# Normed rows of key batches 2 to 7 turned as fp16 halves by DMA transposes and completed by VectorE, in place of float32 transposes on TensorE

### What does this kernel compute?

```python
def softmax_kernel(data, P, is_query):
    dn = data.shape[-1] ** (-0.25)
    ratio = P.shape[0] ** (-0.5)
    dd = jnp.einsum('bhnd,md->bhnm', dn * data, P)
    diag = (jnp.sum(data * data, axis=-1) * 0.5 * dn * dn)[..., None]
    mx = jnp.max(dd, axis=-1, keepdims=True) if is_query else jnp.max(dd)
    return ratio * (jnp.exp(dd - diag - mx) + EPS)

h = _layernorm(x, axis=-1) * (1 + ca) + sa          # x: 8 x 512 x 256
q, k, v = (proj(W) for W in (Wq, Wk, Wv))           # h @ W, 16 heads of 64
qp = softmax_kernel(q, P, is_query=True)
kp = softmax_kernel(k, P, is_query=False)
D_inv = 1.0 / jnp.einsum('bhnm,bhm->bhn', qp, kp.sum(axis=-2))
ctx = jnp.einsum('bhnm,bhne->bhme', kp, v)
out = jnp.einsum('bhme,bhnm,bhn->bhne', ctx, qp, D_inv)
x = x + ga * (out.transpose(0, 2, 1, 3).reshape(b, n, H * DH) @ Wo + bo)
# then: second norm, feed-forward with experts, gated residual
```

### Which lines change?

For batches 2 to 7 the normed rows are cast to the high fp16 half (`xhat_hi`) directly behind the norm, GpSimd subtracts the low half, and SyncE issues one DMA transpose for each half, 128 by 1024 fp16, into the two `qexp` buffers, which the key stage does not use otherwise. ScalarE reads the turned high half and writes `h_f` = high x scale + shift in float32 (`key_h_start`), VectorE adds low x scale (`key_h_complete`), ScalarE copies the sum to the high half of `hT` and takes the token sums (`key_h_hi`), and GpSimd subtracts as before (`key_h_lower`). The eight transposes on TensorE and the four ScalarE copies from PSUM fall away in those batches; batches 0 and 1 and the second norm keep them. `xhat2` has a third buffer, and the loop over batches 1 to 6 has two rounds of three passes.

```diff
--- before.py
+++ after.py
@@ -121,7 +121,7 @@
 
         x_in = sb("x_in", [P, TC, D])
         xhat = sb("xhat", [P, TC, D])
-        xhat2 = [sb(f"xhat2{i}", [P, 2, TC, D], F16) for i in range(2)]
+        xhat2 = [sb(f"xhat2{i}", [P, 2, TC, D], F16) for i in range(3)]
         stats = sb("stats", [P, TC, 6])
         meanvar = sb("meanvar", [P, TC, 2])
         var_eps = sb("var_eps", [P, TC])
@@ -165,6 +165,7 @@
         wk_flat = wk_s[:, :, :, :].rearrange("p s c n -> p (s c n)").bitcast(F32)
         relu0 = [wk_flat[:, T * i:T * (i + 1)] for i in range(2)]
         sum_f = [wk_flat[:, T * (2 + i):T * (3 + i)] for i in range(2)]
+        x_turned = [qexp[i][:, :, :].rearrange("p a b -> p (a b)").bitcast(F16).rearrange("p (j c t) -> p j c t", j=TC, c=DC) for i in range(2)]
         h2T = xhat2[0][:, :, :, :].rearrange("p s a b -> p s (a b)").rearrange("p s (c t) -> p s c t", c=DC)
         z_s = sb("z_s", [ZR, T], F16)
         x_rest = x_in
@@ -235,6 +236,9 @@
         s_xh = sem("xhat_hi")
         s_xl = sem("xhat_lo")
         s_modc = sem("mod_current")
+        s_xth = sem("xhat_hi_turned")
+        s_xtl = sem("xhat_lo_turned")
+        s_hs = sem("h_float_complete")
         s_tr = sem("hT_mm")
         s_hh = sem("hT_hi")
         s_hT = sem("hT_ready")
@@ -382,9 +386,20 @@
             sp.dma_start(wv_s[:, :, :], wv.rearrange("(c p) n -> p c n", p=P)).then_inc(s_wv, 16)
             sp.dma_start(wo_s[:, :, :], wo.rearrange("(c p) n -> p c n", p=P)).then_inc(s_wv, 16)
             sp.dma_start(bo_s[:, :], bo.rearrange("(a n) -> a n", a=1).to_broadcast([B, D])).then_inc(s_wv, 16)
-            with sp.Fori(2, B) as b:
-                sp.wait_ge(s_xhat, b)
-                sp.dma_start(x_in[:, :, :], xv[b]).then_inc(s_x, 16)
+
+            def turn_x(n, part, ready, turned, free, count):
+                sp.wait_ge(ready, n + 1)
+                at_least(sp, free, count)
+                sp.dma_start_transpose(x_turned[part][:, :, :, :].rearrange("p j c t -> p (j c) t"),
+                                       xhat2[n % 3][:, part, :, :].rearrange("p j d -> p (j d)")).then_inc(turned, 16)
+
+            for n in range(1, B):
+                if n < LAST:
+                    sp.wait_ge(s_xhat, n + 1)
+                    sp.dma_start(x_in[:, :, :], xv[n + 1]).then_inc(s_x, 16)
+                if n > 1:
+                    turn_x(n, HI, s_xh, s_xth, s_hh, 4 * n - 2 if n > 2 else 0)
+                    turn_x(n, LO, s_xl, s_xtl, s_hs, 2 * (n - 2))
 
             def turn_hi(b, p):
                 if p == 0:
@@ -497,6 +512,10 @@
                 pool.wait_ge(s_hh, 4 * n + 2 * c + 2)
                 lower(dst[LO][c], h_f[:, c, :], dst[HI][c]).then_inc(s_hT, 1)
 
+            def key_h_lower(n, c):
+                pool.wait_ge(s_hh, 4 * n + 3 + c)
+                lower(hT[:, n, LO, c, :], h_f[:, c, :], hT[:, n, HI, c, :]).then_inc(s_hT, 1)
+
             def x_lower(n, par):
                 pool.wait_ge(s_xh, n + 1)
                 lower(xhat2[par][:, LO, :, :], xhat[:, :, :], xhat2[par][:, HI, :, :]).then_inc(s_xl, 1)
@@ -517,15 +536,15 @@
             def keys(b, par, has_u, has_next):
                 if has_u:
                     key_lower(b - 1, 0)
-                    x_lower(b, par)
                     key_lower(b - 1, 1)
                     key_lower(b - 1, 2)
                     if has_next:
                         ln_power(b + 1)
                     key_lower(b - 1, 3)
                     if has_next:
+                        x_lower(b + 1, (par + 1) % 3)
                         for c in range(DC):
-                            h_lower(b + 1, c, hT_of(b + 1))
+                            key_h_lower(b + 1, c)
                 else:
                     ln_power(b + 1)
                     pool.wait_ge(s_xhat, b + 2)
@@ -537,13 +556,15 @@
                         if k == 3:
                             h_lower(b + 1, 0, hT_of(b + 1))
                             h_lower(b + 1, 1, hT_of(b + 1))
+                    x_lower(b + 1, 1)
 
             ln_power(0)
             x_lower(0, 0)
             keys(0, 0, False, True)
-            with pool.Fori(0, B // 2 - 1) as h:
-                keys(2 * h + 1, 1, True, True)
-                keys(2 * h + 2, 0, True, True)
+            with pool.Fori(0, LAST // 3) as h:
+                keys(3 * h + 1, 1, True, True)
+                keys(3 * h + 2, 2, True, True)
+                keys(3 * h + 3, 0, True, True)
             keys(LAST, 1, True, False)
 
             h2 = [[h2T[:, s, c, :] for c in range(DC)] for s in range(2)]
@@ -819,11 +840,11 @@
                         pe.wait_ge(p_gate, 1)
                     key_product(s, b, wkp_s, bank[KS_BANKS[s % 4]]).then_inc(s_kdd, 1)
                     if has_u and s >= 4:
-                        features(b - 1, 1 - par, s - 4)
-                    if has_next and s == 4:
+                        features(b - 1, (par + 2) % 3, s - 4)
+                    if not has_u and s == 4:
                         pe.wait_ge(s_xhat, b + 2)
                         transpose_x(0, bank[KM_BANK])
-                    if has_next and s == 5:
+                    if not has_u and s == 5:
                         pe.wait_ge(s_hh, 4 * (b + 1) + 2)
                         transpose_x(1, bank[KM_BANK])
                 max_row(b)
@@ -833,16 +854,15 @@
                     mod_columns((6, 7, 8, 9), KM_BANK)
                     gate_rows()
                 if has_u:
-                    if has_next:
-                        pe.wait_ge(s_hh, 4 * (b + 1) + 4)
-                    sums(b - 1, 1 - par, KM_BANK)
+                    sums(b - 1, (par + 2) % 3, KM_BANK)
                     contexts(b - 1, KM_BANK)
 
             keys(0, 0, False, True)
             pe.wait_ge(s_wv, 48)
-            with pe.Fori(0, B // 2 - 1) as h:
-                keys(2 * h + 1, 1, True, True)
-                keys(2 * h + 2, 0, True, True)
+            with pe.Fori(0, LAST // 3) as h:
+                keys(3 * h + 1, 1, True, True)
+                keys(3 * h + 2, 2, True, True)
+                keys(3 * h + 3, 0, True, True)
             keys(LAST, 1, True, False)
 
             def last_lowers():
@@ -1318,18 +1338,31 @@
                     act.wait_ge(p_fold, 2 * half + c + 1)
                     act.activation(wkp_s[:, HI, c, T * half:T * (half + 1)], bank[FOLD_BANKS[half][c]][:, :], ACT.Copy, scale=FOLD_UP).then_inc(p_fh, 1)
 
-            def h_copy(n, c, dst, src, first=False, sums=True):
+            def h_copy(n, c, dst, src, first=False, sums=True, keys=False):
                 if c == 0:
                     act.wait_ge(s_modc, n + 1)
                     if not first:
                         act.wait_ge(s_hT, 2 * n)
-                act.wait_ge(s_tr, 2 * n + c + 1)
+                act.wait_ge(s_tr, 2 * n + c + 1 if keys else 2 * (n - LAST) + 2 + c + 1)
                 act.activation(dst[HI][c], src[:, :], ACT.Identity, bias=mod_cur[:, c:c + 1], scale=mod_cur[:, 2 + c:3 + c]).then_inc(s_hh, 1)
                 act.activation(h_f[:, c, :], src[:, :], ACT.Identity, bias=mod_cur[:, c:c + 1], scale=mod_cur[:, 2 + c:3 + c],
                                accum_out=hsum[:, c, bass.ds(n, 1)] if sums else None).then_inc(s_hh, 1)
 
             def hT_of(b):
                 return [[hT[:, b, s, c, :] for c in range(DC)] for s in range(2)]
+
+            def key_h_start(n):
+                act.wait_ge(s_modc, n + 1)
+                act.wait_ge(s_hT, 2 * n)
+                act.wait_ge(s_xth, 16 * (n - 1))
+                for c in range(DC):
+                    act.activation(h_f[:, c, :].rearrange("p (j t) -> p j t", t=P), x_turned[HI][:, :, c, :], ACT.Identity, bias=mod_cur[:, c:c + 1],
+                                   scale=mod_cur[:, 2 + c:3 + c]).then_inc(s_hh, 1)
+
+            def key_h_hi(n):
+                for c in range(DC):
+                    act.wait_ge(s_hs, 2 * (n - 2) + c + 1)
+                    act.activation(hT[:, n, HI, c, :], h_f[:, c, :], ACT.Copy, accum_out=hsum[:, c, bass.ds(n, 1)]).then_inc(s_hh, 1)
 
             def key_square(n, s, early):
                 act.wait_ge(s_kq, n + 1)
@@ -1378,8 +1411,12 @@
                             act.activation(hi, src, ACT.Copy).then_inc(w_hi, 1)
                     if has_u and s >= 4:
                         feature_copy(b - 1, s - 4)
-                    if has_next and s in (4, 5):
-                        h_copy(b + 1, s - 4, hT_of(b + 1), bank[KM_BANK])
+                    if not has_u and s in (4, 5):
+                        h_copy(b + 1, s - 4, hT_of(b + 1), bank[KM_BANK], keys=True)
+                    if has_u and has_next and s == 6:
+                        key_h_start(b + 1)
+                    if has_u and has_next and s == 7:
+                        key_h_hi(b + 1)
                 if not has_u:
                     act.wait_ge(w_lo, 6)
                 if has_next:
@@ -1387,16 +1424,17 @@
                 if has_u and has_next:
```

(39 more changed lines are left out.)

### What does the profiler show before the change?

The page is one execution under the profiler, slowest core; times in us unless marked ns, Lnnn a source line. Parts: engine busy times, 40 slices in busy tenths (PEclk is TensorE's granted clock), DMA queues, the critical chain, the costliest instruction groups (busy, mean ns, idle before and its releaser), DMA issues.

```text
span 844.4 us, 17350 instructions
## 1 busy us (share of the span) xinstructions
PE 801.0 (95%) x6089; PEld 511.0 (61%) x6089; DVE 643.0 (76%) x1356; ACT 475.1 (56%) x808; POOL 473.4 (56%) x387
## 2 busy tenths in 40 slices
PE   5999999999999999988799999999999999999797
PEld 5445564645455555656477577586586585685665
DVE  5964637374655777898998998989989989989444
ACT  4754645556363546554774854846837837837432
POOL 2461524244241504675886886885866867867623
PEclk9999999999999999999999999999999999999999
DMA  8700000000000000231240422412403403404200
GB/s 319 211 1 26 11 16 25 0 25 0 25 0 25 1 1 2 50 61 51 61 90 13 123 61 52 117 25 70 116 18 69 112 12 80 100 12 100 57 32 26
DMA packets 83148, 46.39 MB, mean 55 GB/s; under 512 B 71874, under 2 KB 76554, under 8 KB 83106
## 3 DMA queue, kind: packets, MB, share of 16 engines
q1 hardware_dynamic: 83106, 45.84, 21.5%
HBM read 24.79 MB, written 4.25 MB: 34 GB/s over the span
## 4 chain that ended last, share of the span: by engine, by line
issue 28%; PE 26%; POOL 22%; DVE 18%; ACT 3%; DMA 1%; SPq 0%; POOLq 0%; DVEq 0%; ACTq 0%
POOL kexp L490 7%; PE bank L742 5%; PE bank L726 5%; POOL w L490 4%; POOL work L553 3%; POOL xhat L490 3%; DVE xhat L1741 2%; PE bank L994 2%; POOL rstd L494 2%; DVE featT L2001 1%; POOL wkp_s L490 1%; DVE mx L1948 1%; PE bank L895 1%; DVE qsum L1980 1%; PE bank L759 1%
## 5 line engine op out<-in xcount | busy, mean ns | idle before, releaser
L490 POOL TENSOR_TENSOR kexp<-scores,kexp 128x1024 f16<-128x1024 f32 x30 | 65.8, 2193 | 108.1 <-ACT kexp L1348 108.1
L490 POOL TENSOR_TENSOR wkp_s<-sq_f,wkp_s 128x512 f16<-128x512 f32 x64 | 82.8, 1294 | 50.6 <-DVE wkp_s L1944 48.0
L1765 DVE TENSOR_REDUCE kdg<-sq_f 128x8 f32<-128x512 f32 x64 | 43.8, 684 | 86.7 <-ACT sq_f L1338 86.7
L726 PE MATMUL bank<-wk_s,hT 128*128 128x512 f16 x384 | 93.3, 379 | 1.1 <-DVE wkp_s L1758 1.1
L895 PE MATMUL bank<-hT,wq_s 128*128 (+1 forms) x384 | 93.3, 380 | 0.0
L726 PE MATMUL bank<-wkp_s,hT 128*128 128x512 f16 x384 | 93.3, 379 | 0.0
L742 PE MATMUL bank<-kexp,xhat 128*128 128x512 f16 x384 | 89.0, 379 | 2.5 <-DVE kexp L1934 1.4
L976 PE MATMUL bank<-xhat,wi_s 128*128 128x512 f16 x336 | 81.7, 379 | 2.9 <-DVE hT L2370 1.6
L553 POOL TENSOR_TENSOR work<-work,qrec 128x512 f32<-128x512 f32 x64 | 69.9, 1093 | 23.0 <-DVE qrec L1983 23.0
L490 POOL TENSOR_TENSOR w<-work,w 128x512 f16<-128x512 f32 x64 | 74.6, 1170 | 10.5 <-ACT w L1421 10.5
L994 PE MATMUL bank<-wo_s,kexp 128*128 128x256 f16 x672 | 77.6, 272 | 0.0
(11 more groups left out here) (193 smaller groups left out, 1733.7 us busy)
## 6 DMA issues: line engine op xcount, KB each, us to landing
x_in<-in_L_attn_x SPq DMA_DIRECT2D x16, 512.0 KB, 3.4
work<-k_scratch SPq DMA_DIRECT2D x7, 512.0 KB, 3.8
out_x<-xhat SPq DMA_DIRECT2D x7, 512.0 KB
scores<-w SPq DMA_TRANSPOSE x128, 2.5
row_a<-rows_scratch SPq DMA_DIRECT2D x8, 256.0 KB, 3.5
hT<-in_wk_t SPq DMA_DIRECT2D x1, 1024.0 KB, 7.1
featT<-in_L_attn_Wk SPq DMA_DIRECT2D x1, 1024.0 KB, 9.1
kexp<-in_L_attn_Wq SPq DMA_DIRECT2D x1, 1024.0 KB, 8.2
```

What stands on the lines that cost most here:

```text
L490: return pool.tensor_tensor(out, value, hi, ALU.subtract)
L726: op = pe.matmul(dst[:, :], hT[:, b, st, c, j * P:(j + 1) * P], w[:, mv, c, half * T:(half + 1) * T], start=(a == 0 and c == 0), stop=(a = ...
L1765: dve.tensor_reduce(kdg[s % 2][:, :], heads(sq_f[s % 2][:, :]), AX.X, ALU.add).then_inc(s_kdg, 1)
```

### What were the times without the change?

| | |
|---|---|
| time, median of 3 (lowest, highest) | 850.31 us (850.14 to 850.42) |
| profiled execution: own time, span in the trace | 846.15 us, 844.4 us |
| granted TensorE clock, mean | 0.996 of full speed |
| TensorE matmuls busy | 801.0 us, 95% of the span |
| VectorE, ScalarE, GpSimd busy | 643.0, 475.1, 473.4 us (76%, 56%, 56%) |
| TensorE idle from 130 to 330 us, by the waits that ended it | 2.4 us |
| TensorE, matmul busy from 210 to 230 us | 19.75 of 20.00 us |
| one pass of `keys` (from one maximum's matmul to the next, 196.33 to 234.41) | 38.08 us |
| GpSimd's subtraction for the low half of `xhat2` | 2.13 us each |
| input load `x_in`, issue to landing | 3.4 us (512 KB) |

### What was expected?

TensorE's unbroken matmul stream was taken to set the pace: 7.5 us of transposes removed less 1.0 us of new waits at the batch maxima gives 6.5 us, from 850.3 to 843.8 us, range 842.3 to 847.5 us.

### Faster or slower?

The edit saved 0.64% of the run time.

The changed kernel took 843.68 us (842.19 to 844.38) where the kernel before took 850.14 us (845.67 to 850.43) beside it; the ratio is 0.9936, with a 95% interval of 0.9919 to 0.9953. It is faster by 6.5 us.

The account below looks back on a forecast made before the run.

Parts of the forecast that it names:

- The removed stretch: TensorE's stream, batches 2 to 7: 48 float32 transposes at 0.156 us fall away, 1.25 us a batch, about 7.5 us.
- this wait: TensorE, first transpose group of a batch: its wait for the normed rows may add a little to the gain.
- What is given back: Batch maximum: two ScalarE passes delay it 0.94 us against 0.76 us slack; 0.2 us wait a batch, 1.0 us in all.
- VectorE's two additions: VectorE, key batches 2 to 7: the two added passes fit in its idle time before the last key product's work.
- The transfers: DMA transposes of both halves: wanted near 229 us; even 5 us each behind a 3.4 us load is in time or nearly.
- The feared other side: Low half lands 3 us late, TensorE waits about 2 us at each maximum, some 855 us; slower by over 0.2%: 0.06.

### Why the prediction of 843.8 us was right, and which terms of it were off

**What the gain is.** The kernel became 6.5 us faster (850.14 to 843.68 us) because TensorE, which issues matmuls without a break in the key stage, no longer makes 48 float32 transposes. The decisive number: with the eight transposes of a pass issued again and read by nobody, all else as changed, a pass took 38.26 us instead of 37.05 us, and the kernel 853.2 us, 2.3 us of it a single wait that came with the longer loop body. With everything about order and buffers kept and only the turning put back on TensorE, the passes were 38.1 us as before, but for one with the same wait of 2.3 us, and the kernel took 851.3 us, against 850.1 us for the kernel before. So the gain does not lie in the early split of the rows, the third buffer or the new loop.

**The removed stretch was sized a little too large.** The prediction took 0.156 us for one transpose, the busy time of the group divided by its count, hence 1.25 us a pass and 7.5 us in all. From start to start, four transposes took 0.44 us in their second place and 0.73 us in the first, where some wait for the normed rows was part of it: 1.17 us a pass, 7.0 us in six. The prediction had held possible that this wait would come on top of the 1.25 us; it did not. The difference comes from the ends of the records, which overlap the matmul behind (217.94 plus 0.66 is 218.60, but the next matmul starts at 218.43). The Trainium skill, "Perfetto Trace Analysis", section "Tensor Engine Instruction (MATMUL, LD_WEIGHTS)", says that for TensorE the end time in a profile is estimated from the instruction's size. This trace agrees, with an overlap of 0.17 and 0.16 us after the two groups of four. Count the start of the next matmul, not the end of the last.

**What is given back was right in its place and too large in its size.** The prediction had ScalarE's two reads of the turned rows delay the batch maximum by 0.94 us against a slack of 0.76 us, so that TensorE would wait 0.2 us in each pass, 1.0 us in all. The reads took 1.51 us together, overlapping by 0.10 us, and the square of the pass's last product of the keys, which ScalarE takes behind them, started 2.19 us after that product on TensorE (227.25 less 225.06), before 1.50 us (230.73 less 229.23): 0.69 us later. VectorE's two additions, which the prediction had fit into idle time ahead of that point, ran to 228.14 us, past the end of the square at 227.83. So the maximum ended 4.99 us after the start of the same product (230.05 less 225.06), before 4.21 us (233.44 less 229.23): 0.78 us later, not 0.94. That uses up the whole slack, and the weight load of the maximum came 0.15 us late. It had led its matmul by 0.21 us, though, and that took up most of it: TensorE's matmuls lost 0.05 us a pass, 0.3 us in all, not 1.0. The path has no reserve left. With the reads of the turned rows made twice, TensorE waited 1.2 us at each of six maxima, passes grew by 1.4 us, and the kernel took 856.1 us.

**One small term was not seen.** The four feature matmuls that wait for GpSimd's last subtraction started 0.10 us later in two of five passes (0.51 us of wait instead of 0.40, 0.27 instead of 0.17) and as before in the other three: 0.2 us in all. Why in these two was not tried. A pass without it gains 1.17 - 0.05 = 1.12 us, a pass with it 1.02 us. From one maximum to the next the five passes gained 1.01, 1.13, 1.11, 1.03 and 1.12 us, 5.4 us together. Six passes at this mean make 6.5 us, as do the terms, 7.0 - 0.3 - 0.2, and 6.5 us was timed. The gain of the first changed pass could not be read, as stretches at the low clock lie in it in both kernels. The prediction's errors lay on both sides: 0.5 us too much removed, 0.7 us too much given back, 0.2 us not seen. That its sum of 6.5 us equals the measured one to a tenth is luck; that it lies near is not.

**The transfers have room.** The feared other side, a low half of the turned rows that lands 3 us late and a kernel of some 855 us, did not come. Turning 128 by 1024 fp16 took 3.2 us from issue to landing against 2.5 us for half that size in the query stage. By the median, the second half was there some 5.6 us before it was read, and VectorE's completing pass waited for ScalarE alone. The Trainium skill, "DMA: Bandwidth & Descriptors", section "DMA Transpose (X-bar)", gives 2-byte types alone (bf16, fp16) for this turning, on what it calls the ucode-transpose path. No run here tries another type. The kernel turns fp16 halves and gets float32 back by VectorE's addition.

**The clock does not make the gain.** The profiled executions of the two kernels differ by only 2.1 us, with 10.4 us more at the low TensorE clock after the change, which accounts for up to 5.2 us. But the execution of the kernel before that was profiled, at a mean granted clock of 0.996, was unusually quick. The median of the mean granted clock was 0.990 in nine executions of the changed kernel and 0.990 in 18 of the kernel before, so the 6.5 us stand at an equal clock. In which stretches the clock usually falls stays open, since each kernel was profiled once.

### What carries over to other kernels?

Where an engine issues without a break, taking instructions out of its stream gains their stretch from start to start, even if other engines do more work for it: here 10 us more on VectorE, the new reads on ScalarE and twelve DMA transposes came with about 0.5 us given back of the 7.0 us. Before such a trade, find the wait that ends next when the stream gets shorter and price what is put in front of it: the slack of 0.76 us at the batch maximum was used up, and another 1.5 us a pass on ScalarE cost 12.4 us, more than the whole gain. Compare the granted clock of two profiled executions before their difference is read as the effect of a change.

### What did the runs show of the hardware that was not expected?

A loop of three passes with the transposes on TensorE waited 2.3 us without a releaser where its second round began, with 16 packets of an instruction queue in the stage, three of them around the wait. Two passes with them, or three without, showed no such wait and 5 and 7 packets, none at that place. So 24 transposes more in a long loop body came with a stop that no dependency explains. That instructions were being fetched there was not tried by itself.

Waits of 1.2 us at the maxima seem to have cost more than themselves. In the kernel with ScalarE's reads made twice, three of six were followed by stretches at 1.2 GHz, and it was 12.4 us slower than the changed kernel where the passes alone account for 6 times 1.4, or 8.4 us. Its mean granted clock had the median 0.985 against 0.990, which is 8 to 9 us more at half speed, worth some 4 us, and that is the rest. That the waits brought the clock down was not isolated.
